# The first group of a fused attention and expert kernel: halved first weights laid out by the host, a few products of zeros ahead, later mask table and output splits, and a moved value buffer

## What was changed

The host lays out the input and the first weights so that one partition's row is contiguous, with the key weights and the first quarter of the query weights in two halves. Each half is loaded, split and used by itself, and the first keys begin with the high parts. Nine products of zeros run on TensorE before any data is there. In the first group the values and the first head's transposes and outputs go to two other banks, the value rows are copied within the on-chip memory by DMA and not by VectorE, the mask table is filled later, and the splits of the query and output weights stand later in the order of ScalarE and VectorE. For all groups the value buffer begins 128 bytes into a 512-byte line (448 before), and the split value weights lie 320 bytes further. The diff, cut to its core:

```diff
 LEAD = 48
+WARM = 9
 LINE = 512
-APART_X, APART_V, APART_Q, APART_O, APART_DOWN, APART_Y = 320, 448, 192, 64, 64, 448
+APART_X, APART_V, APART_Q, APART_O, APART_DOWN, APART_Y = 320, 128, 192, 64, 64, 448
 BIG = 3e38
...
+        raw_wq[0] = carve(raw, [(DC, 2 * HD), (DC, 2 * HD)])
         raw_wo = [carve(raw[:, g * RQ:], [(REP, D)])[0] for g in range(KV)]
-        raw_wk, raw_wv = carve(raw[:, KV * RQ:], [(DC, KV * HD), (DC, KV * HD)])
+        *raw_wk, raw_wv = carve(raw[:, KV * RQ:], [(DC, 2 * HD), (DC, 2 * HD), (DC, KV * HD)])
...
+        at_v = n_q + n_k + APART_X // 4
         wq_sb, wk_sb, wv_sb = (split_area[:, a:b].rearrange("p (a c n) -> p a c n", a=2, c=DC)
-                               for a, b in ((0, n_q), (n_q, n_q + n_k), (n_q + n_k, n_q + 2 * n_k)))
+                               for a, b in ((0, n_q), (n_q, n_q + n_k), (at_v, at_v + n_k)))
...
-        AT_WK, AT_WQ, AT_WV, AT_WO = 1, (2, 4, 5, 6), 3, (7, 8, 9, 10)
+        AT_WK, AT_WQ0, AT_WV, AT_WQ, AT_WO = (1, 2), (3, 4), 5, (4, 6, 7, 8), (9, 10, 11, 12)
...
         def head_banks(i, g):
 
+            if isinstance(i, int) and i == 0 and g == 0:
+                return (yp, mp)
             return qp if isinstance(i, int) and i == NG - 1 and g == KV - 1 else po
+
+        def value_banks(i):
+
+            return (yp, mp) if isinstance(i, int) and i == 0 else qp
+
+        def half_cols(b):
+            return slice(2 * b * HD, 2 * (b + 1) * HD)
...
             load_x(0)
-            sp_.dma_start(raw_wk, wk.rearrange("(c p) n -> p c n", p=P)).then_inc(wk_loaded, 16)
+            wk_halves = wk.rearrange("(b p) (c n) -> b p c n", p=P, c=DC)
+            wq_halves = wq_first.rearrange("(b p) (c n) -> b p c n", p=P, c=DC)
...
+            for b in range(2):
+                sp_.dma_start(raw_wk[b], wk_halves[b]).then_inc(wk_loaded[b], 16)
+            for b in range(2):
+                sp_.dma_start(raw_wq[0][b], wq_halves[b]).then_inc(wq0_loaded[b], 16)
+            sp_.dma_start(raw_wv, wv.rearrange("(c p) n -> p c n", p=P)).then_inc(wv_loaded, 16)
+            for g in range(1, KV):
+                sp_.dma_start(raw_wq[g], wq_rows[:, :, (g - 1) * REP * HD:g * REP * HD]).then_inc(wq_loaded[g], 16)
             sp_.dma_start(gate_sb[:, :, :], gate_wt.rearrange("(c p) n -> p c n", p=P)).then_inc(gate_loaded, 16)
             load_x(1)
+
+            sp_.wait_ge(v_lo, 1)
+            sp_.dma_start(v_sb[0:WIN, 0, :, :].bitcast(F32), v_sb[0:WIN, 1, :, :].bitcast(F32)).then_inc(v_moved, 16)
+            sp_.dma_start(v_sb[WIN:P, 2, :, :].bitcast(F32), v_sb[WIN:P, 1, :, :].bitcast(F32)).then_inc(v_moved, 16)
+            sp_.wait_ge(v_lo, 2)
+            sp_.dma_start(v_sb[0:WIN, 2, :, :].bitcast(F32), v_sb[0:WIN, 3, :, :].bitcast(F32)).then_inc(v_moved, 16)
...
+            def first_keys():
+
+                for (a, m), sem_x, sem_w in zip(PARTS, (xt_hi, xt_lo, xt_lo), (w_hi, w_hi, w_lo)):
+                    pe.wait_ge(sem_x, 1)
+                    pe.wait_ge(sem_w, AT_WK[0])
+                    for g in range(2):
+                        for c in range(DC):
+                            last = pe.matmul(qp[0][:, g * GT:(g + 1) * GT], wk_sb[:, a, c, g * HD:(g + 1) * HD],
+                                             xt[:, m, c, :], start=(a == HI and m == HI and c == 0 and g == 0),
+                                             stop=(a == LO and c == DC - 1), skip_group_check=True)
+                last.then_inc(k_done, 1)
+                pe.wait_ge(w_lo, AT_WK[1])
+                for g in range(2, KV):
+                    last = product(pe, qp[1][:, (g - 2) * GT:(g - 1) * GT],
+                                   lambda a, c: wk_sb[:, a, c, g * HD:(g + 1) * HD],
+                                   lambda a, c: xt[:, a, c, :], range(DC))
+                last.then_inc(k_done, 1)
+
+            def warm_up():
+
+                pe.wait_ge(zero_ready, 1)
+                for n in range(WARM):
+                    pe.matmul(yp[:, 0:P], x1_cur[:, 0, 0:P], x1_cur[:, 0, 0:P], start=True, stop=True)
...
                     if po is not qp:
-                        need(pe, o_lo, 2 * s + b - 1)
+                        if isinstance(s, int) and s == 0:
+                            pe.wait_ge(v_lo, b + 1)
+                        elif not (isinstance(s, int) and s == 1):
+                            need(pe, o_lo, 2 * s + b - 1)
...
-                        pe.wait_ge(v_ready, i + 1)
+                        if isinstance(i, int) and i == 0:
+                            pe.wait_ge(v_moved, 16 * 3)
+                        else:
+                            pe.wait_ge(v_ready, i)
...
+            warm_up()
+            first_keys()
+            project_q(0, 0)
+            project_v(0, (0,))
+            scores(0, 0)
+            project_v(0, (1,))
+            project_q(0, 1)
             pe.wait_ge(ident_ready, 1)
-            project_k(0)
-            project_q(0, 0)
-            scores(0, 0)
-            project_v(0)
-            project_q(0, 1)
             group(0, True, False)
...
                     prob_hi(i, g)
+                    if first and g == 0:
+                        split_q(3)
+                    elif first:
+                        split_o(g - 1)
...
-                        if not (last and g >= 2):
+                        if not (last and g >= 2) and not (first and g == 0):
                             copy_q(*nxt2, b)
+                    if first and g == 0:
+                        copy_q(*nxt2, 0)
+                        copy_q(*nxt2, 1)
...
             xt_hi_of(0)
-            act.wait_ge(wk_loaded, 16)
-            split_hi(wk_sb[:, HI, :, :], raw_wk)
-            split_q(0)
-            copy_k(0)
+            for b in range(2):
+                act.wait_ge(wk_loaded[b], 16)
+                split_hi(wk_sb[:, HI, :, half_cols(b)], raw_wk[b])
+            for b in range(2):
+                act.wait_ge(wq0_loaded[b], 16)
+                split_hi(wq_sb[:, HI, :, half_cols(b)], raw_wq[0][b])
+            copy_k(0, (0,))
+            copy_k(0, (1,))
             act.wait_ge(wv_loaded, 16)
             split_hi(wv_sb[:, HI, :, :], raw_wv)
             copy_q(0, 0, 0)
+            split_q(1)
             copy_q(0, 0, 1)
-            split_q(1)
+            v_hi_of(0, (0,))
+            split_q(2)
             exps(0, 0, 0)
-            v_hi_of(0)
+            v_hi_of(0, (1,))
             exps(0, 0, 1)
-            split_q(2)
-            split_q(3)
             copy_q(0, 1, 0)
...
                     if first and g == 0:
                         split_q(3)
+                    elif first:
+                        split_o(g - 1)
...
+            dve.memset(x1_cur[:, 0, 0:P], 0.0).then_inc(zero_ready, 1)
             xt_lo_of(0)
-            split_lo(wk_sb[:, LO, :, :], raw_wk, wk_sb[:, HI, :, :], AT_WK)
-            split_q(0)
+            for b in range(2):
+                split_lo(wk_sb[:, LO, :, half_cols(b)], raw_wk[b], wk_sb[:, HI, :, half_cols(b)], AT_WK[b])
+            for b in range(2):
+                split_lo(wq_sb[:, LO, :, half_cols(b)], raw_wq[0][b], wq_sb[:, HI, :, half_cols(b)],
+                         AT_WQ0[b])
             split_lo(wv_sb[:, LO, :, :], raw_wv, wv_sb[:, HI, :, :], AT_WV)
-            set_mask(0)
             split_q(1)
+            v_lo_of(0, (0,))
             maxes(0, 0)
-            normalise(0, 0, (0,))
-            v_lo_of(0)
-            normalise(0, 0, (1,))
-            v_copies(0)
             split_q(2)
+            v_lo_of(0, (1,))
+            normalise(0, 0)
             group(0, True, False)
...
+    def halves(a):
+
+        return a.reshape(DC, P, 2, 2 * HD).transpose(2, 1, 0, 3).reshape(2 * P, DC * 2 * HD)
+
+    def turned_groups(a):
+
+        return a.reshape(NG, GT, DC, P).transpose(0, 3, 2, 1).reshape(NG * P, DC * GT)
+
     arrays = {
-        "x": put("L0_attn_x").reshape(B * T, D), "x_t": put("L0_attn_x").reshape(B * T, D).T,
-        "wq": put("L0_attn_Wq"), "wk": put("L0_attn_Wk"), "wv": put("L0_attn_Wv"), "wo": put("L0_attn_Wo"),
+        "x": put("L0_attn_x").reshape(B * T, D), "x_t": turned_groups(put("L0_attn_x")),
+        "wq_first": halves(put("L0_attn_Wq")[:, :REP * HD]), "wq": put("L0_attn_Wq")[:, REP * HD:],
+        "wk": halves(put("L0_attn_Wk")), "wv": put("L0_attn_Wv"), "wo": put("L0_attn_Wo"),
```

More of the change, by code:

```diff
@@ L301, in stage_weight, with attention_phase @@
     act.activation(w.stage_weight, turned[0:2 * w.per_slot, 0:P], ACT.Copy).then_inc(w.weight_staged, 1)
-def attention_phase(nc, block, sem, raw, split_area, experts, x, x_t, wq, wk, wv, wo, gate_wt, ffn_loads, x1_dram, x1t_dram, keep):
+def attention_phase(nc, block, sem, raw, split_area, experts, x, x_t, wq_first, wq, wk, wv, wo, gate_wt, ffn_loads, x1_dram, x1t_dram, keep):
     ident, ffn_loaded = keep.ident, keep.ffn_loaded
@@ L364, in attention_phase @@
         x_loaded, res_loaded = sem("x_loaded"), sem("res_loaded")
```

(102 more changed lines are left out.)

4 lines of the change are left out of this document (removed).

## The program it belongs to

```python
def _local_attn(x, Wq, Wk, Wv, Wo):
    q = (x @ Wq).reshape(B, nb, WIN, HK, nrep, HD)
    k = (x @ Wk).reshape(B, nb, WIN, HK, HD)
    v = (x @ Wv).reshape(B, nb, WIN, HK, HD)
    k_prev = jnp.concatenate([jnp.zeros_like(k[:, :1]), k[:, :-1]], axis=1)
    v_prev = jnp.concatenate([jnp.zeros_like(v[:, :1]), v[:, :-1]], axis=1)
    kcat = jnp.concatenate([k_prev, k], axis=2)
    vcat = jnp.concatenate([v_prev, v], axis=2)
    ...
    scores = jnp.einsum('bnqhrd,bnkhd->bnhrqk', q, kcat) * scale
    scores = jnp.where(allowed[None, :, None, None], scores, NEG)
    attn = jax.nn.softmax(scores, axis=-1)
    out = jnp.einsum('bnhrqk,bnkhd->bnqhrd', attn, vcat)
    return out.reshape(B, T, H * HD) @ Wo
...
x = _layernorm(x + _L0_attn_ref(x, L0_attn_Wq, L0_attn_Wk, L0_attn_Wv, L0_attn_Wo), axis=-1)
x = _layernorm(x + _L0_ffn_ref(x, L0_ffn_gate_w, ..., L0_ffn_down_B), axis=-1)
```

## The kernel as it stood

| what | value |
|---|---|
| median of 3 runs | 1185.68 us (1185.61 to 1187.77) |
| the profiled execution: time, span | 1185.88 us, 1184.1 us |
| TensorE matmul busy | 1155.7 us (98%) |
| VectorE busy | 858.3 us (72%) |
| ScalarE busy | 623.3 us (53%) |
| GpSimd busy | 66.0 us (6%) |
| chain that ended last, TensorE's share | 91% |

### Profiler output for the unedited kernel

How to read it: one execution, slowest core, us unless ns; L and a number is a source line. 1 busy time by engine, 2 the same in 40 slices (tenths; PEclk the granted TensorE clock), 3 DMA queues, 4 the chain that set the end, 5 groups by cost and what they waited for, 6 DMA issues and landing times.

```text
span 1184.1 us, 24032 instructions
## 1 busy us (share of the span) xinstructions
PE 1155.7 (98%) x8272; PEld 1080.3 (91%) x8272; DVE 858.3 (72%) x2596; ACT 623.3 (53%) x1786; POOL 66.0 (6%) x80
## 2 busy tenths in 40 slices
PE   6999999999999999999999999999999999999995
PEld 6999999999999999999999999888888888888884
DVE  5776766766766766766767688777887787788776
ACT  5765656656566656656666577534333333333331
POOL 3000000000000000000000002300000001000000
PEclk9999999999999999999999999999999999999999
DMA  4131001001001001011010001402020221202001
GB/s 165 50 128 37 27 9 35 27 9 35 27 9 35 8 27 35 0 35 35 0 35 27 9 27 43 135 1 72 21 72 19 71 71 36 71 18 71 18 19 36
DMA packets 40256, 47.55 MB, mean 40 GB/s; under 512 B 2392, under 2 KB 31768, under 8 KB 40216
## 3 DMA queue, kind: packets, MB, share of 16 engines
q1 hardware_dynamic: 40216, 47.04, 12.6%
HBM read 34.15 MB, written 12.88 MB: 40 GB/s over the span
## 4 chain that ended last, share of the span: by engine, by line
PE 91%; DVE 4%; ACT 2%; issue 2%; DMA 0%; POOL 0%; DVEq 0%; POOLq 0%; SPq 0%; ACTq 0%
PE bank L96 74%; PE bank L605 9%; PE bank L620 5%; PE bank L667 1%; DVE raw L1577 1%; ACT wo_area L1486 1%; DVE wo_area L1537 1%; PE bank L659 1%; DVE raw L1569 1%; DVE raw L1586 1%; ACT attn_prob L760 0%; ACT raw L1476 0%; DVE raw L1603 0%; DMA raw<-wk 0%; PE bank L1190 0%
## 5 line engine op out<-in xcount | busy, mean ns | idle before, releaser
L760 ACT ACTIVATE attn_prob<-attn_neg_s,attn_neg_max 128x128 f32<-128x128 f32 x512 | 198.8, 391 | 116.3 <-DVE attn_neg_max L915 116.3
L96 PE MATMUL bank<-x1t_in,split_area 128*128 128x256 f32 x1920 | 246.7, 284 | 9.3 <-DVE split_area L890 7.8
L96 PEld LDWEIGHTS bank<-x1t_in,split_area 128*128 128x128 f32 x1920 | 233.7, 190 | 9.9 <-issue 9.7
L96 PE MATMUL bank<-wo_area,attn_o_sb 128*128 128x256 f32 x1536 | 192.6, 282 | 0.0
L96 PEld LDWEIGHTS bank<-wo_area,attn_o_sb 128*128 128x128 f32 x1536 | 184.0, 189 | 0.2
L890 DVE TENSOR_TENSOR turned<-bank,turned 128x512 fp32r<-128x512 f32 x128 | 82.4, 686 | 99.7 <-ACT turned L746 99.6
L96 PE MATMUL bank<-wo_area,split_area 128*128 128x512 f32 x552 | 142.9, 393 | 2.9 <-DVE wo_area L1537 2.7
L1486 ACT ACTIVATE wo_area<-raw 128x512 fp32r<-128x512 f32 (+1 forms) x96 | 60.7, 632 | 159.3 <-DVE raw L1586 95.1
L746 ACT ACTIVATE turned<-bank 128x512 fp32r<-128x512 f32 x128 | 69.7, 595 | 129.3 <-PE bank L620 129.1
L605 PE MATMUL bank<-attn_kt,attn_q_sb 128*128 128x128 f32 x1024 | 126.6, 277 | 0.7 <-ACT attn_q_sb L768 0.7
L96 PEld LDWEIGHTS bank<-wo_area,split_area 128*128 128x128 f32 x552 | 101.1, 188 | 25.9 <-DVE wo_area L1537 6.3
(11 more groups left out here) (171 smaller groups left out, 1643.4 us busy)
## 6 DMA issues: line engine op xcount, KB each, us to landing
attn_xt_raw<-x_t SPq DMA_DIRECT2D x16, 256.0 KB, 2.7
attn_x_res<-x SPq DMA_DIRECT2D x16, 256.0 KB, 3.0
x_dram<-x_cur SPq DMA_DIRECT2D x16, 256.0 KB, 3.1
x1t_dram<-x1t_cur SPq DMA_DIRECT2D x16, 256.0 KB, 2.1
x1t_in<-x1t_dram SPq DMA_DIRECT2D x8, 512.0 KB, 6.7
ffn_x_res<-x_dram SPq DMA_DIRECT2D x8, 512.0 KB, 3.9
out<-ffn_summed SPq DMA_DIRECT2D x7, 512.0 KB, 2.8
raw<-wq SPq DMA_DIRECT2D x4, 512.0 KB, 8.6
```

The source lines that it names most:

```text
L96: last = eng.matmul(out, stationary(a, c), moving(b, c), start=start and m == 0, stop=stop and m == n - 1, skip_group_check=True)
L760: last = act.activation(out, src, ACT.Exp, bias=neg_max[:, n:n + 1], scale=-1.0, accum_out=row_sum[:, n:n + 1])
```

## Forecast, written ahead of the run

The prediction took TensorE to bound the kernel once going, so first-group savings arrive at the end; its terms were summed to 8.5 to 9 us, with new short waits against them, giving 1176.8 us, range 1172.5 to 1180.8.

## Timing with the edit

New time over old: 0.9884, so faster.

| | before | after |
|---|---|---|
| median | 1185.64 us (1185.51 to 1187.77, 4 runs) | 1172.56 us (1172.16 to 1172.63, 4 runs) |
| ratio to before | | 0.9884, 95% interval 0.9873 to 0.9896 |
| the profiled execution's span | 1184.1 us | 1170.4 us |
| TensorE busy | 1155.7 us (98%) | 1153.6 us (99%) |
| VectorE, ScalarE busy | 858.3, 623.3 us | 857.6, 623.7 us |

The kernel became 13.1 us faster. Beside the products of zeros the same work is done; what went is idle time of TensorE, slow products at the start, and, unforeseen, a little of each group of the steady loop and most of one wait at the start of the expert layer.

What follows compares the result with a forecast made beforehand.

Steps and rivals of the forecast that it cites:

- TensorE is without a gap from 100 us on: Steady part: TensorE is busy without a gap between 100 and 200 us, so a microsecond taken from the first group arrives at the end.
- The moved value buffer and weights touch every group; I count them as nothing: All groups: the new places of the value buffer and value weights were given no effect on the time.
- The change acts almost only: Whole kernel: the change was said to act almost only in the first group.
- The strongest way to a slower kernel: Every group: 768 value products each lose 15 ns at the buffer's new place, 11.5 us lost against 9 won, giving 1188 us.
- Start, 2.9 us sooner by key weights in halves and high parts first: First key products: low part leaves the chain, high part halves, transfer loses an estimated one microsecond; about 2.9 us.
- Products of zeros, 1.3 us: First 48 products: slow ones and waits cost 2.3 us; zeros start the engine earlier, a gap before the keys stays; 1.3 us.
- The wait of the second head's transposes for the first head's output, 2.2 us, and the slow scores behind it, 1.6: First group: other banks remove the 2.50 us wait and probabilities come sooner, 2.2 us; scores without their slow spell, another 1.6.
- 0.5 for the transposes and smaller waits: First group: a further 0.5 us won from the transposes and smaller waits.
- New short waits: Against the gain: ScalarE has the same splits to make and copies the keys only behind all four halves; no size given.

## Afterwards

### Why the direction was right and the size too small

The prediction said that TensorE is without a gap from 100 us on, so that time taken from the first group arrives at the end; that holds. The kernel fell from 1185.64 to 1172.56 us, 13.1 us, where 8.5 to 9 were forecast (the terms add up to 8.5; the time is at the fast end of the range, 1172.5 to 1180.8). The main cause is the first group, about 9.8 us, read at its gate logits, the small product that every group has at its end. About 3.7 us more come from the new places of the value buffer and of the split value weights, in the loop, and 0.84 from a copy that the change moved in the expert layer. Of these 14.35 us some 0.7 went again at the end of the profiled execution, where the last twelve products ran at half pace (in some traces of either program they do, in others not).

- **"The moved value buffer and weights touch every group; I count them as nothing": this step failed.** They were worth 3.7 us. With nothing but these two places moved in the old kernel, it took 1182.03 us (ratio 0.9960, interval 0.9946 to 0.9973), and a steady group 45.51 us and not 45.81, exactly as in the changed kernel. With only the buffer put back in the changed kernel, or only the weights, a group took 45.67: each place is worth about half. The prediction took a TensorE without gaps as a TensorE at a fixed pace. Products of 256 columns go at two paces, 24 of them in about 2.73 or 2.83 us from their first start to the start behind them (0.09 more behind products of another shape), and the places of buffers decide which.
- **"The change acts almost only" in the first group: failed in a second place.** The copy of the last gate logits, moved behind VectorE's first subtraction in the expert layer, cut TensorE's first wait there from 1.42 to 0.58 us. All six traces of the changed program have the short wait, both of the old program the long one; no run moves the copy alone.
- **The strongest way to a slower kernel had the wrong sign.** It had each of the 768 head outputs, the products that read the moved value buffer, lose 15 ns, for 11.5 us. They did lose, but about 1 ns: 12 of them went from 1.58 to 1.59 us. Against that, per group, two runs of output products behind them and one of query products won 0.10 us each with the moved buffer, and one output run lost 0.09; with the moved weights one output run won 0.09 and the value products 0.05.
- **Start, 2.9 us sooner by key weights in halves and high parts first: right.** The first key products begin at 4.80 us, not 7.79: 2.99. The low part that is no longer waited for gives 1.24 of it and the halved high part 0.43. The rest, about 1.3 where 1 was guessed for the transfer, is as much as the input allowed, for the first half was there when ScalarE was done with the input. With the first keys held until both halves were split, they began at 7.50, after 2.56 us of idle time, and ran slow: the lead at the first gate logits shrank by 3.26 us, more than the 2.70 by which they began later.
- **Products of zeros, 1.3 us: right, or somewhat low.** Without them the first twelve key products took 2.90 us, not 1.66, and all after them came 1.5 us later than in the kernel after; against the trace whose loads landed soonest it is 2.3.
- **The wait of the second head's transposes for the first head's output, 2.2 us, and the slow scores behind it, 1.6: right.** 2.50 us of idle time are gone and the scores take 1.79 us, not 3.37. Between the second scores (26.60 us before, 20.80 after) and the fourth the lead grew from 5.80 to 9.76 us, 3.96. With the first head put back into the common banks a wait of 1.81 us returned and 1.4 to 1.6 us were lost; the scores behind it kept their full pace. So the other banks are what removes the wait, but the slow scores would have gone without them. That the new order of the copies had shortened the wait by then (1.81 us against 2.50) was not tried alone.
- **"0.5 for the transposes and smaller waits": too small.** The wait for the copied queries (0.7 us) and the one for the low part of the values (1.5 us) both went; that this is so because the values have banks of their own and half of them stand before the scores was not tried alone. 0.7 and 0.3 us came in their place. That is 1.2, not 0.5, and the larger part of what the first group gave beyond its forecast.
- **New short waits: right.** They are 0.7 and 0.3 us. The prediction put them on ScalarE's splits and late copies of the keys; the longer one hung on the landing of the second half of the key weights (5.73 us) and on its two splits, and none on the copies. The value rows' copies by DMA ended no wait of TensorE in the first 60 us.

So the main cause of the outcome is the first group, shown by 9.85 us of lead at its gate logits (10.7 in the trace whose loads landed soonest); the error of the forecast is for the most part the 3.7 us of the loop, shown by the old kernel with the two places alone.

What stays open is why the pace of a run of products hangs on a buffer that it doesn't read. The output products' own operands were not moved within their 512-byte lines, yet their pace changed with the two places. That a run takes over the pace of the one ahead is not shown: in the kernel after, head outputs at about 119 ns each are followed by output products at 113.

### What to carry to other kernels

Where an engine is busy without a gap, its pace is still a term: compare the length of one repeated group to a hundredth of a microsecond before counting a moved buffer as nothing, for here 0.3 us in 45 were won in every group. Look through the whole diff for what else it moves: one copy in another stage gave 0.84 us. At the start of a kernel, sum the waits between all first products and not only the longest, and keep the first real products directly behind any that serve to raise the pace. Test a place by itself in the old kernel: that showed in one run what two variants of the new one could only show as halves.

### What the runs showed of the hardware

**Two paces of the same product.** At full clock, products of 256 columns ran at about 113 or 118 ns each, steady over a whole run of 24 behind its first product, with granted clock 1.00 (the 2.4 GHz level). Which one a run got changed when a buffer moved by less than a 512-byte line. The Trainium skill's page "TensorE: Matmul & The Clock Gate", section "Back-to-back issue gap", gives N / 1.2 ns for the slow clock and N / 2.4 + 2.5 ns for the fast one as isolated gaps, which it sets apart from streams with weight loads such as these: 213 and 109 ns for 256 columns, as estimates. The slow one agrees with the trace (213 ns from start to start in the first 21 products of the kernel before); the fast one is below both paces measured here.

**The clock at the start.** The first 21 products of the kernel before stood 213 ns apart, which is 256 columns at 1.2 GHz, the lower level of the clock; from 12.6 us on they stood 113 ns apart. A view of that stretch still says 1.00 (11 products in 2.41 us), for the trace holds no entry of the granted clock before 12.52 us. Later it does: 0.57 in the mean of 36 to 40 us, with the slow scores (0.50 from 36.41 to 39.83 us). At the start of a kernel the products' own spacing has to be read.

```profile
7.79:10.20 2.41, 2.41 (x11) 2.41 (x12) 0.88 (x1) 1.06 (x1) 2.14 (x4) 1.00 1.01 360
...
36.00:40.00 4.00, 4.00 (x23) 4.00 (x23) 3.23 (x14) 1.96 (x7) 0.00 (x0) 0.57 0.00 0
```

The products of zeros began at 213 ns too. The first clock entry, 1.00, came at 3.90 to 4.46 us in four traces with them and at 6.00 us in the fifth (value weights put back); there the first twelve key products took 2.13 us, not 1.66.

**Idle time and pace.** Pauses of 2.50 us (kernel before), 2.38 us (the same with both places moved) and 2.56 us (first keys held) were followed by half pace (granted clock 0.52, 0.52 and 0.57 over the products behind them), one of 1.81 us (common banks) was not (1.00). The length of the last pause alone doesn't settle it: behind pauses of 2.02 us before and 1.96 us after the last twelve products took 1.68 us at 1.00 and 2.93 us at 0.50.

**Landing of the first loads.** In four traces with the same start, the first scores began between 12.44 and 13.24 us. In the soonest (value buffer put back) the second half of the key weights had landed when ScalarE was ready for it, in the latest (kernel after) ScalarE waited for it until 5.73 us; in the one with the value weights put back, the start was slow because of the clock. An 0.8 us effect in the first group can't be read from one start time.
